# RWKV6 mixer gated by a binarised FFN: weight preparation in steps with their own semaphores, weight loads issued after x

## The edit

- ScalarE waits for x to land before it issues the four FFN weight loads, and their order is w1 columns, w1 rows, w2 columns, w2 rows, each with a semaphore.
- SyncE's loads fall into three groups: `first_loads` (now with wx0), `mix_loads` and the rest.
- Each preparation has a semaphore of its own, and the waits stand in the step that uses the result, once, for row 0. The clearing of `Rx` waits for the signs of w1 alone, and the first FFN matmul no longer waits for it.
- ScalarE takes the signs of w1 ahead of the copies of x; VectorE's preparation is spread between the steps of row 0.
- The first three bodies and the last two are written out as lists in the order that the loop has; the sequence of the row steps on each engine is the one that it was.

```diff
-        first_loads = [(ident_s, ident), (mu0_s, mu0)]
-        loads = [(wx0_f, wx0), (wx2_f, wx2), (xb_s, x_bias), (wr_s, wr), (wk_s, wk),
...
+        first_loads = [(ident_s, ident), (wx0_f, wx0), (mu0_s, mu0)]
+        mix_loads = [(xb_s, x_bias), (wx2_f, wx2), (ww1_s, ww1), (ww2_f, ww2), (bw2_s, b_w2), (b1_s, b1)]
+        loads = [(wr_s, wr), (wk_s, wk), (u_s, bonus), (masks_f, level_masks), (ones_s, head_ones),
+                 (wv_s, wv), (wg_s, wg), (b2_s, b2), (gnw_s, gn_w), (gnb_s, gn_b), (wo_s, wo)]
...
+        def once(eng, s, n, value=1):
+
+            if isinstance(n, int) and n == 1:
+                eng.wait_ge(s, value)
...
# ScalarE
-            act.dma_start(w1_rows_s, w1_rows).then_inc(ffn_w_loaded, 16)
-            act.dma_start(w2_rows_s, w2_rows).then_inc(ffn_w_loaded, 16)
-            act.dma_start(w1_cols_s, w1_cols).then_inc(ffn_w_loaded, 16)
-            act.dma_start(w2_cols_s, w2_cols).then_inc(ffn_w_loaded, 16)
+            act.wait_ge(x_loaded, 16)
+            act.dma_start(w1_cols_s, w1_cols).then_inc(w1_cols_loaded, 16)
+            act.dma_start(w1_rows_s, w1_rows).then_inc(w1_rows_loaded, 16)
+            act.dma_start(w2_cols_s, w2_cols).then_inc(w2_cols_loaded, 16)
+            act.dma_start(w2_rows_s, w2_rows).then_inc(w2_rows_loaded, 16)
...
             def gelu(n, p, _, m):
-                if m == 0 and isinstance(p, int) and p == 0:
-                    act.wait_ge(alphas_ready, 1)
+                if m == 0:
+                    once(act, alpha1_ready, n)
+                    once(act, mix_loaded, n, 16 * len(mix_loads))
...
-            x_out(1, 0, 0)
-            x_high(1, 0, 0)
-            y0_high(1, 0, 0)
-
-            act.wait_ge(ffn_w_loaded, 64)
...
-            act.wait_ge(setup_dve, 1)
-            act.wait_ge(setup_pool, 1)
...
+            def sign_in(n, p, _):
+                act.wait_ge(w1_cols_loaded, 16)
+                act.activation(sign1[:, :, :].rearrange("p a b -> p (a b)"), w1_cols_s, ACT.Sign)\
+                    .then_inc(sign1_done, 1)
...
+            def first():
+                do(sign_in, ROW0)
+                do(x_out, ROW0)
+                do(x_high, ROW0)
+                do(abs_in, ROW0)
+                do(y0_high, ROW0)
+                do(sign_out, ROW0)
+                do(abs_out, ROW0)
+                do(gelu, ROW0, 0)
+                do(gelu, ROW0, 1)
+                do(xpw_tanhs, ROW0)
+                do(xp_tanhs, ROW0)
...
# GpSimd
-            pool.wait_ge(sign_done, 1)
-            pool.memset(Rx[:, :, :], 0.0).then_inc(setup_pool, 1)
-            pool.wait_ge(setup_dve, 1)
-            pool.wait_ge(alphas_ready, 1)
+            def clear_rx(n, p, _):
+                pool.wait_ge(sign1_done, 1)
+                pool.memset(Rx[:, :, :], 0.0).then_inc(rx_zero, 1)
...
# VectorE
             def mix(n, p, _, o):
 
+                if o == 0:
+                    once(dve, mix_loaded, n, 16 * len(mix_loads))
+                    once(dve, alpha2_ready, n)
...
+            def first():
+                do(ln_stats_step, ROW0)
+                do(split_wx0, ROW0)
+                do(ln_apply, ROW0)
+                do(shift, ROW0)
+                do(first_mix, ROW0)
+                do(y0_low, ROW0)
+                do(alpha_in, ROW0)
+                do(split_wx2, ROW0)
+                do(split_ww2, ROW0)
+                do(alpha_out, ROW0)
+                do(masks_in, ROW0)
+                do(scale_gn, ROW0)
+                do(centre_wv, ROW0)
+                do(split_xpw, ROW0)
+                do(split_xp, ROW0)
+                do(mix, ROW0, 0)
+                do(mix, ROW0, 1)
...
# TensorE
             def ffn1(n, p, _, m):
                 if m == 0:
+                    once(pe, sign1_done, n)
                     pe.wait_ge(xh_ready, n)
                     pe.wait_ge(xl_ready, n)
...
-            pe.wait_ge(first_loaded, 16 * len(first_loads))
-            x_transpose(1, 0, 0)
-            pe.wait_ge(setup_dve, 1)
-            pe.wait_ge(sign_done, 1)
-            pe.wait_ge(setup_pool, 1)
```

More of the change, by code:

```diff
@@ L287, in decay_of, with rows @@
                 .to_broadcast([P, T // (2 * m), m])
[L289 to L296, removed]
+        ROW0, ROW1, ROW2 = (1, 0, 0), (2, 1, 1), (3, 2, 2)
+        ROWY, ROWZ = (B - 1, B - 2, B - 2), (B, B - 1, B - 1)
+        def rows(eng, first, body, last):
+            first()
             with eng.Fori(2, B - 1) as i:
@@ L361, in body, with last @@
                 do(store, K)
-            rows(sp, body)
+            def last():
+                do(load_residual, ROWY)
+                do(store, ROWY)
+                do(load_residual, ROWZ)
+                do(store, ROWZ)
+            rows(sp, first, body, last)
             sp.wait_ge(stored, 16 * B)
@@ new lines, in abs_in, with abs_out @@
+            def abs_in(n, p, _):
+                act.wait_ge(w1_rows_loaded, 16)
+                act.activation(w1_rows_s, w1_rows_s, ACT.Abs).then_inc(abs1_done, 1)
+            def abs_out(n, p, _):
+                act.wait_ge(w2_rows_loaded, 16)
+                act.activation(w2_rows_s, w2_rows_s, ACT.Abs).then_inc(abs2_done, 1)
+            def first():
[10 more added lines that the diff above has]
+                do(xp_tanhs, ROW0)
+                do(gelu, ROW0, 2)
+                do(w_tanh, ROW0)
+                do(gelu, ROW0, 3)
+                do(gelu, ROW0, 4)
+                do(r_out, ROW0)
+                do(decay, ROW0)
+                do(gelu, ROW0, 5)
+                do(k_out, ROW0)
+                do(gelu, ROW0, 6)
+                do(gelu, ROW0, 7)
+                do(v_out, ROW0)
+                do(x_out, ROW1)
+                do(x_high, ROW1)
+                do(expand, ROW0, 0)
+                do(g_tanh, ROW0)
+                do(z_out, ROW0)
+                do(y0_high, ROW1)
+                do(gelu, ROW1, 0)
+                do(gelu, ROW1, 1)
+                do(xpw_tanhs, ROW1)
+                do(xp_tanhs, ROW1)
+                do(z_tanh, ROW0)
+                do(expand, ROW0, 1)
+                do(gelu, ROW1, 2)
+                do(expand, ROW0, 2)
+                do(expand, ROW0, 3)
+                do(w_tanh, ROW1)
+                do(expand, ROW0, 4)
+                do(gelu, ROW1, 3)
+                do(gelu, ROW1, 4)
+                do(r_out, ROW1)
+                do(decay, ROW1)
+                do(expand, ROW0, 5)
+                do(gelu, ROW1, 5)
+                do(k_out, ROW1)
+                do(kt_out, ROW0)
+                do(gelu, ROW1, 6)
+                do(gelu, ROW1, 7)
+                do(o_square, ROW0, 0)
+                do(v_out, ROW1)
+                do(o_square, ROW0, 1)
+                do(x_out, ROW2)
+                do(x_high, ROW2)
+                do(expand, ROW1, 0)
+                do(o_affine, ROW0, 0)
+                do(o_affine, ROW0, 1)
+                do(g_tanh, ROW1)
+                do(z_out, ROW1)
+                do(y0_high, ROW2)
+                do(gelu, ROW2, 0)
+                do(gelu, ROW2, 1)
+                do(xpw_tanhs, ROW2)
+                do(xp_tanhs, ROW2)
+                do(z_tanh, ROW1)
+                do(expand, ROW1, 1)
+                do(gelu, ROW2, 2)
+                do(expand, ROW1, 2)
+                do(expand, ROW1, 3)
+                do(w_tanh, ROW2)
+                do(expand, ROW1, 4)
+                do(gelu, ROW2, 3)
+                do(gelu, ROW2, 4)
+                do(r_out, ROW2)
+                do(decay, ROW2)
+                do(expand, ROW1, 5)
+                do(gelu, ROW2, 5)
+                do(k_out, ROW2)
+                do(kt_out, ROW1)
+                do(gelu, ROW2, 6)
@@ L524, in body @@
                 do(z_out, F)
-                do(y0_high, later(A))
+                do(y0_high, A)
                 do(gelu, A, 0)
@@ L545, in body, with last @@
                 do(gelu, A, 6)
-            rows(act, body)
+            def last():
+                do(gelu, ROWZ, 7)
+                do(o_square, ROWY, 0)
+                do(v_out, ROWZ)
+                do(o_square, ROWY, 1)
+                do(expand, ROWZ, 0)
+                do(o_affine, ROWY, 0)
+                do(o_affine, ROWY, 1)
+                do(g_tanh, ROWZ)
+                do(z_out, ROWZ)
+                do(z_tanh, ROWZ)
+                do(expand, ROWZ, 1)
+                do(expand, ROWZ, 2)
+                do(expand, ROWZ, 3)
+                do(expand, ROWZ, 4)
+                do(expand, ROWZ, 5)
+                do(kt_out, ROWZ)
+                do(o_square, ROWZ, 0)
+                do(o_square, ROWZ, 1)
+                do(o_affine, ROWZ, 0)
+                do(o_affine, ROWZ, 1)
+            rows(act, first, body, last)
         @block.gpsimd
@@ L626, in body @@
                 do(o_power, K, 1)
-                do(x_low, later(A))
+                do(x_low, A)
                 do(h_low, A, 0)
@@ L644, in body, with last @@
                 do(h_low, A, 5)
```

(316 more changed lines are left out.)

236 lines of the change are left out of this document (179 added, 57 removed).

## The program it belongs to

```python
def reference(x, ...):                      # x: 16 sequences, 512 tokens, 256 channels
    xn = layernorm(x)
    s = attn(xn)                            # RWKV6
    g = silu(ffn(xn))
    return x + s * g

def attn(x):                                # 4 heads, keys 4 x 32, values 4 x 64
    delta = shifted(x) - x
    xp = tanh((x + delta * mu0) @ W_x0.T)   # 5 ranks of 32
    mus = einsum(xp, W_x2) + x_bias         # five mixes: r, w, k, v, g
    r = (x + delta * mu_r) @ W_r.T          # k, v and g likewise
    w = -exp(tanh((x + delta * mu_w) @ W_w1.T) @ W_w2.T + b_w2)
    o = scan(S = exp(w) * S + k v ; o = r (S + u k v))
    o = group_norm(o) * gn_weight + gn_bias
    return (o * silu(g)) @ W_o.T

def ffn(x):                                 # hidden width 1024
    bw = mean(abs(w), axis=1) * sign(w)     # for w1 and w2
    return gelu(x @ bw1.T + b1) @ bw2.T + b2
```

## Baseline

| what | value |
|---|---|
| time, median of 3 runs | 878.08 us (876.5 to 881.57) |
| profiled execution | 877.7 us, span of the trace 875.8 us |
| busy share of the span | TensorE 89%, VectorE 80%, ScalarE 73%, GpSimd 62% |
| granted TensorE clock over the span | 0.979 of full speed |
| one 128x2048 sign or absolute value on ScalarE | 1.90 us, four of them from 25.37 to 32.67 us |
| table load ahead of the first gelu (ScalarE) | 1.28 us at 38.33 us |
| first gelu | 39.63 us |
| split of xpw, split of xp (VectorE, row 0) | 0.69 us each, at 43.62 and 44.40 us |

### Its profile

The page is one execution under the profiler, slowest core; times in us unless marked ns, Lnnn a source line. Parts: engine busy times, 40 slices in busy tenths (PEclk is TensorE's granted clock), DMA queues, the critical chain, the costliest instruction groups (busy, mean ns, idle before and its releaser), DMA issues. The chain is left out here.

```text
span 875.8 us, 23455 instructions
## 1 busy us (share of the span) xinstructions
PE 782.7 (89%) x8512; PEld 433.2 (49%) x8512; DVE 701.3 (80%) x1237; ACT 639.4 (73%) x1046; POOL 539.1 (62%) x392
## 2 busy tenths in 40 slices
PE   0378999999999999999999999999999999999745
PEld 0134464645555464645545464645546464555433
DVE  2747897889888888889888888888888788987653
ACT  1667969686886968687886968687796868688431
POOL 1254857757584856758485766758485775758311
PEclk9999999999999999999999999999999999999957
DMA  8010202002020302002030302102030301201000
GB/s 329 0 48 3 72 2 84 16 25 73 11 85 0 96 0 80 16 21 75 6 89 0 96 0 57 39 16 79 3 93 0 96 0 37 59 12 61 25 26 25
DMA packets 41115, 40.60 MB, mean 46 GB/s; under 512 B 6400, under 2 KB 39936, under 8 KB 40576
## 3 DMA queue, kind: packets, MB, share of 16 engines
q1 hardware_dynamic: 40512, 36.05, 13.7%
q10 hardware_dynamic: 576, 4.19, 1.2%
HBM read 23.45 MB, written 8.39 MB: 36 GB/s over the span
## 5 line engine op out<-in xcount | busy, mean ns | idle before, releaser
L571 POOL TENSOR_TENSOR hl<-hf,hh 128x512 f16<-128x512 f32 x128 | 173.8, 1362 | 116.4 <-ACT hf L393 116.1
L408 ACT ACTIVATE Rx<-RK 32x256 f32<-32x256 f32 x384 | 160.8, 419 | 21.2 <-DVE RK L804 15.6
L580 POOL TENSOR_TENSOR yy<-yt,xnT 128x1024 f32<-128x1024 f32 x80 | 159.7, 1997 | 5.9 <-DVE yt L722 5.7
L722 DVE SCALAR_TENSOR_TENSOR yt<-front_ps,xb_s,delta 128x512 f32<-128x512 f32 x160 | 111.8, 739 | 29.6 <-PE front_ps L959 29.4
L393 ACT ACTIVATE hh<-hid_ps,b_s,alpha 128x512 f16<-128x512 f32 x128 | 99.3, 776 | 28.2 <-PE ffn_ps L959 25.2
L959 PE MATMUL hid_ps<-xh,sign 128*128 128x512 f16 x256 | 98.3, 384 | 15.9 <-POOL Rx L616 15.9
L608 POOL TENSOR_TENSOR rs<-ss,minus_half 128x8 f32<-128x8 f32 x32 | 57.1, 1799 | 85.1 <-DVE ss L834 85.1
L791 DVE COPY_PREDICATED PT<-masks_s,back_ps 128x512 f32<-128x512 uint8 x96 | 87.5, 912 | 23.0 <-PE back_ps L959 22.5
L393 ACT ACTIVATE hf<-hid_ps,b_s,alpha 128x512 f32<-128x512 f32 x128 | 99.2, 775 | 0.0
L959 PE MATMUL hid_ps<-xl,sign 128*128 128x512 f16 x256 | 98.0, 383 | 0.0
L959 PE MATMUL ffn_ps<-hh,sign 128*128 128x512 f16 x256 | 97.5, 381 | 0.0
(11 more groups left out here) (122 smaller groups left out, 1567.1 us busy)
## 6 DMA issues: line engine op xcount, KB each, us to landing
xt<-in_x SPq DMA_DIRECT2D x16, 512.0 KB, 4.2
xres<-in_x SPq DMA_DIRECT2D x16, 512.0 KB, 3.9
out_y<-xres SPq DMA_DIRECT2D x16, 512.0 KB, 3.1
xps<-xph SPq DMA_DIRECT2D x128, 32.0 KB, 1.8
xps<-xpl SPq DMA_DIRECT2D x128, 32.0 KB, 1.8
w_stage<-in_w_rows ACTq DMA_DIRECT2D x1, 1024.0 KB, 6.0
yt<-in_w_rows ACTq DMA_DIRECT2D x1, 1024.0 KB, 8.3
Rx<-in_w_cols ACTq DMA_DIRECT2D x1, 1024.0 KB, 10.6
```

Source lines behind the costliest of these rows:

```text
L408: last = act.activation(dst, src, ACT.Copy)
L571: pool.tensor_tensor(hl[:, m % 2, :], hf[:, m % 2, :], hh[:, m % 2, :], ALU.subtract)\
L580: pool.tensor_tensor(yy[:, o % 2, :].rearrange("p (a t) -> p a t", a=HB), yt[:, o % 2, :].rearrange("p (a t) -> p a t", a=HB), xnT[:, :, 1 ...
L722: last = dve.scalar_tensor_tensor(yt[:, o % 2, a * T:(a + 1) * T], front_ps[:, a * T:(a + 1) * T], xb_s[:, a, k:k + 1], delta[:, a, :], AL ...
```

## Timing with the edit

The edit saved 0.94% of the run time.

| what | before | after |
|---|---|---|
| time, median (range) | 877.57 us (876.21 to 881.57, 6 runs) | 869.84 us (868.66 to 870.52, 6 runs) |
| profiled execution / span | 877.7 / 875.8 us | 870.22 / 868.4 us |
| granted TensorE clock over the span | 0.979 | 0.972 |
| x landed (first statistics of the layer norm) | 12.08 us | 4.22 us |
| first FFN matmul | 34.74 us | 18.68 us |

The ratio is 0.9906, with a 95% interval of [0.9885, 0.9927]: the kernel became 7.7 us faster, with 10.5 forecast. The six runs of before include the three that stand ahead of the prediction.

What follows compares the result with a forecast made beforehand. The start was taken as bound by loads, then setup barriers; last weights near 22 us plus setup and waits put the first mix near 33 to 35 us, gaining about 10.5 from 878.08: 867.5 us predicted, between 861.5 and 873.0.

Steps and rivals of the forecast that it cites:

- a lead at the start is kept: Loop: TensorE is busy 45.71 of 47 us, so what is cut from the start stays cut.
- x lands early: Start, loads: x should land near 5.5 us, where the layer norm began at 12.08 us before.
- the last weights near 22 us: Start, loads: bytes stay the same, and with the late issue the last weights should land near 22 us.
- the start of the first mix: Row 0 on VectorE: first mix forecast near 33 to 35 us, against 45.14 us before.
- the second alpha: Setup, after the absolute value: a 2.28 us reduction and a scaling, about 2.45 us on the forecast path.
- VectorE's own list gives about the same: Setup on VectorE: its list was said to put the first mix also near 33 to 35 us.
- the setup work as only moved: Setup on VectorE: its work was taken as only moved by the change.
- The strongest way to no gain: ScalarE's queue: a weight load landing ten microseconds late holds the whole front; time stays at 877 us.

## Looking back

### Why the prediction was right in its mechanism, with a gain a quarter below the forecast

**The main cause.** The changed kernel is 7.7 us faster (0.9906 of before, [0.9885, 0.9927]) because the first mix of row 0 (VectorE's step behind the first mixing matmuls, where the pipeline gets going) begins 7.75 us earlier, at 37.39 instead of 45.14 us, and 7.4 us of that lead are still there at the end of the span. It takes both halves of the change. With the barriers split but the weights issued at once, so that they share the DMA engines with x, x landed at 11.82 us and the gain was 1.7 us (0.9981); with the late issue alone in the kernel before, x landed at 4.25 us and the gain was 1.2 us (0.9986, at the edge of the noise). Either half leaves the other wait in place. VectorE works through its setup steps in a fixed order, its list. With x late, the list from the low half of y0 on starts at 27.27 us; with the old barrier, the setup starts when all other weights have landed, at 23.48 us, and ScalarE waits for the alphas until 38.16 us. Only with both gone does the list start at 20.87 us and let the gelus and tanh steps run beside it. The second half is three things, the waits taken apart, the small loads regrouped and the setup steps reordered; which of them weighs how much was not measured.

**Right: a lead at the start is kept.** I had argued from TensorE's 45.71 busy us of 47 in the loop that what the start saves stays saved. The difference to before is 7.75, 7.76 and 7.82 us at the first mixes of rows 0, 1 and 2. The bodies written out as lists add nothing to it that shows: the lead hardly changes behind the first mix, and 7.4 us of it are there at the end.

**Right: x lands early, the last weights near 22 us.** x landed at 4.22 us (forecast 5.5, from the 4.2 us of a load elsewhere) and the last weights at 21.2. The total of the loads did not change (329 GB/s over the first 20 us, 342 before); their order did. In the trace of the kernel before, the 512 packets of x, of 1 KB each, moved among 378 packets of 8 KB of the FFN weights (3.1 MB); in the changed kernel no packet of these weights moved before x was through. The Trainium skill, in "DMA: Bandwidth & Descriptors", section "Queues, rings and completion order", says that a DMA engine takes turns between the queues that have work for it, packet by packet; this agrees with x landing at 11.8 to 12.1 us when ScalarE's queue is filled at the same time, and at 4.2 us when it is not.

**The mis-sized term: the start of the first mix.** I had it at 33 to 35 us and it came at 37.39. The forecast gain of 10.5 us puts it at 34.6, so it came 2.8 us late, and that is the shortfall in the time (7.7 against 10.5 us). The sum behind it was loose from the start: the last weights at 22 us, an absolute value of 1.90, the second alpha of 2.45, 2.7 of masks and centring and two splits of 0.69 make 30.4 us, and the 2.6 to 4.6 us of waits that were added had no row behind them. I had also said, without a sum, that VectorE's own list gives about the same. The path was that list, and it started late and ran long:

- I named the last weights, their absolute value (done at 24.4 us) and the second alpha as the path. The reduction for that alpha could have begun at 24.4 us and began at 30.44, since the splits of wx2 and ww2 stood ahead of it in VectorE's list. The list was the path: 16.0 us without a gap, from 20.87 to 36.86. With 4.9 us of it moved behind the second mix, the first mix came at 33.45 us and the kernel took 866.34 us (0.9849).
- I had taken the setup work as only moved. The split of ww2, within that list, took 2.2 us beside a subtraction of GpSimd (28.27 to 30.52 us); it took 0.5 us in the kernel before, where GpSimd stood (29.96 to 30.51). That is 1.7 us of the 16.0.
- I had no price for the order on ScalarE. x was transposed at 11.0 us and lay in PSUM until 14.27, since the signs of w1, which waited for their load until 12.45, stood ahead of its copy; the start of VectorE's list hung on that copy. With the signs put behind the two copies the list started 3.1 us earlier, the first mix came at 34.27 us and the kernel took 866.63 us (0.9859). About 2.0 us of that lead were left by the second mix, and 1.7 us came from the clock at row 1.

Either reordering alone is worth more than the 2.8 us at the first mix; less of it is left later, 2.6 and 2.0 us at the third mix of row 0. The strongest way to no gain that I named, a late weight load that holds ScalarE's queue and with it the copies of x, happened in part: the queue held the copies, by 3 us and not 10, and not behind a late load (the last weights landed at 21.2 us, forecast 22).

**What the clock took.** In the changed kernel the granted clock is 0.50 from 28.9 to 39.2 us, which is 1.2 GHz. It fell when TensorE had run four matmuls since 25.0 us and none since 28.3, and TensorE stood on until 36.24 us:

```profile
30.00:39.00 9.00, 2.76 (x7) 1.04 (x8) 8.07 (x17) 0.49 (x1) 0.43 (x2) 0.50 0.05 15
```

(Columns: busy us and instructions of PE, PEld, DVE, ACT, POOL, then clock, DMA share and GB/s.) The pair of matmuls ahead of the first mix took 1.01 us there, where the pair ahead of the second took 0.59. It is a small term here; with the signs of w1 behind the copies of x the level stayed at 0.50 for longer, and 1.1 us of the lead were gone by the second mix.

The kernel before is not free of it, though its windows read 1.00 from 30 to 40 us. Its trace has no clock record ahead of 39.7 us (that of the changed kernel none ahead of 22.1), and a stretch without a record reads 1.00. Its matmuls stand 0.42 or 0.43 us apart from 35.1 to 39.4 us, after TensorE had stood for 15.88 us, and 0.21 or 0.22 us apart from 39.8 on:

```profile
35.97 0.63 PE L959 MATMUL hid_ps<-xl,sign 128*128 128x512 f16 x1
...
36.40 0.63 PE L959 MATMUL hid_ps<-xh,sign 128*128 128x512 f16 x1
...
39.76 0.38 PE L959 MATMUL front_ps<-y0h,wx_l 128*128 128x512 f16 x1
...
39.97 0.38 PE L959 MATMUL front_ps<-y0l,wx_h 128*128 128x512 f16 x1
```

So the 0.979 and 0.972 over the span do not measure what the change costs in clock. At row 1 the twelve rank matmuls (those with W_x0) start over 4.0 to 4.1 us, from the first to the last, in the kernel before, in the changed kernel and with part of VectorE's list moved behind the second mix; with the signs of w1 behind the copies of x, where the clock stayed at 1.00, they start over 2.4 us. The Trainium skill, in "TensorE: Matmul & The Clock Gate", section "Wait — 56ns, not 53.3ns?", gives 426.7 ns and 215.7 ns from start to start for 512 columns at the two levels; the 0.43 and the 0.21 to 0.22 us of the rank matmuls of row 1, at 0.50 and at 1.00, agree.

### What to carry to other kernels

When loads and barriers at the start both stand ahead of the first real work, removing one of them may show almost nothing (1.2 and 1.7 us here) and both together far more than the sum (7.7 us); do not drop either on its own measurement. After such a change read each in-order engine's list up to the first step of the pipeline: the path is the list without idle times, and an item on it that only later steps need costs its full length, as does an item that waits for a load ahead of one whose data is there. A lead won ahead of a loop in which one engine is full stays, so a few microseconds at the first step can be counted at the end, here to about 2 us. Read such a lead at a later step too: work moved behind the first step can outlast the wait that it was meant to fill (3.9 us of lead became 2.6 by the third mix), and a clock that falls in one execution and not in the other looks like a gain of the edit (1.7 us).

### What the runs showed of the hardware that was not expected

Some of VectorE's setup steps cost two to seven times as much when GpSimd works on SBUF beside them. The first mix of x with mu0 (two instructions) took 3.04 us in the changed kernel's start, beside GpSimd's subtraction for the low half of x (16.33 to 18.53 us), and 3.10 us beside the same subtraction before the change; in the loop of the kernel before, at 774.01 us, where GpSimd stood, it took 1.40 us. The split of ww2 took 1.06 and 1.15 us in the changed kernel, beside GpSimd's subtraction from 27.34 to 30.37 us, and before the change, where GpSimd stood:

```profile
29.96 0.23 DVE L883 CAST ww_h<-ww_f 128x128 f16<-128x128 f32 x1
30.22 0.29 DVE L884 TENSOR_TENSOR ww_l<-ww_f,ww_h 128x128 f16<-128x128 f32 x1
```

In the kernel that has the split of ww2 behind the second mix, its second instruction waited for all of a GpSimd sum, by the timeline:

```profile
38.39 0.22 DVE L1119 CAST ww_h<-ww_f 128x128 f16<-128x128 f32 x1
...
38.61 2.00 POOL L733 TENSOR_TENSOR yy<-yt,xnT 128x1024 f32<-128x1024 f32 x1 [0.50 <-DVE yt L946]
...
38.64 2.12 DVE L1121 TENSOR_TENSOR ww_l<-ww_f,ww_h 128x128 f16<-128x128 f32 x1
...
40.68 0.24 DVE L1097 CAST masks_s<-sgt 64x192 uint8<-64x192 f32 x1
```

GpSimd starts 0.03 us ahead and ends at 40.61 us; VectorE's instruction ends at 40.76, 0.15 us behind it. The Trainium skill, in "SBUF — State Buffer", section "Who interferes with whom", states this: a VectorE instruction with two inputs in SBUF contends with a GpSimd instruction that reads SBUF, and whichever starts first keeps the other waiting for its whole length. These rows agree.
